# First stage on raw x: centred gate and projection weights, gates ahead of the projections

### What is the reference?

```python
def _ln(x): return (x - mean(x)) / sqrt(var(x) + 1e-5)
xn = _ln(x)                                   # x: 16 x 256 tokens of 128
# attention block on xn
h = _ln(xn) * g1 + b1
q, k, v = h @ Wq + bq, h @ Wk + bk, h @ Wv + bv   # 16 query heads, 4 key/value heads of 8
q, k = rope(q), rope(k)
x1 = xn + softmax(q k^T / sqrt(8), causal, window 32) v @ Wo + bo
attn = x1 + gelu((_ln(x1) * g2 + b2) @ Wf1 + bf1) @ Wf2 + bf2
# experts on xn: 8 experts of width 448, two per token
scores = xn @ gate_w.T
(mult, idx) = route(scores)                   # top 2; a softmax for each, in which an expert counts
                                              # only if (top - score) / max(|score|, top) <= 0.02
y = sum over both experts of mult * (silu(xn @ w1.T) * (xn @ w3.T)) @ w2.T
out = x + attn + y
```

### What does the change do?

The products of the first stage take x itself. Gate and g1-scaled projection weights are first multiplied by the matrix I - 1/128, which subtracts each column's mean, so no mean has to be taken off x. The gates have products of their own, ahead of the projections; their scores lack the factor 1/std, which is put on the pair distances (rsA), and the projections get both factors in the scaling that was there (rsq). Projection groups 0 to 3 stand behind the gates on TensorE, groups 4 to 7 behind the rank products. VectorE takes all statistics first, normalises groups 0 to 2 before the routing and groups 3 to 7 between the one-hot chunks. The load of x comes in eight parts, each group transposed by TensorE as it lands. The transposed x of all groups lies in the buffer of w2, whose load waits for the last projection and now stands ahead of the stores of xn.

```diff
-            for i in range(4):
-                part = slice(4 * i, 4 * i + 4 if i < 3 else NT)
-                sp.dma_start(x_sb[:, part, :], xv[:, part, :]).then_inc(x_in[i], 16)
+            for g in range(GROUPS_A):
+                sp.dma_start(x_sb[:, 4 * g:4 * g + 4, :], xv[:, 4 * g:4 * g + 4, :]).then_inc(x_in[g], 16)
...
+            sp.wait_ge(qkv_psum, GROUPS_A)
+            sp.dma_start(w2_sb, w2).then_inc(w2_in, 16)
             for g in range(GROUPS_A):
                 sp.wait_ge(xn_ready, g + 1)
                 sp.dma_start(xnv[:, 4 * g:4 * g + 4, :], xn_sb[:, 4 * g:4 * g + 4, :]).then_inc(xn_stored, 16)
-            sp.dma_start(w2_sb, w2).then_inc(w2_in, 16)
...
+                nc.gpsimd.tensor_tensor(rs1, vxn, nhalf_sb, ALU.pow).then_inc(var_xn, 1)
+                pool.wait_ge(var_xn, 4)
+                nc.gpsimd.tensor_tensor(rsq, rs1, rsA, ALU.mult).then_inc(rstd_1, 1)
...
-            for g in range(GROUPS_A + 1):
-                if g < GROUPS_A:
-                    if g < 4:
-                        dve.wait_ge(x_in[g], 16)
-                    stats_of_x(g)
-                if g > 0:
-                    normalise(g - 1)
+            EARLY = 3
+            for g in range(GROUPS_A):
+                dve.wait_ge(x_in[g], 16)
+                stats_of_x(g)
+            for g in range(EARLY):
+                normalise(g)
...
-            dve.wait_ge(qkv_kept, GROUPS_A)
+            dve.wait_ge(scores_kept, 2)
...
                 place(c)
+                for g in ((), (3, 4), (5, 6), (7,))[c]:
+                    normalise(g)
...
+                link(nc.vector.tensor_scalar(dist, dist, 0.0, None, ALU.max))
+                nc.vector.tensor_tensor(dist, dist, bc(rsA.rearrange("p (a t b) -> p a t b", a=1, b=1), [P, 2, NT, E]),
+                                        ALU.mult).then_inc(dist_ready, 1)
...
+            dve.wait_ge(bias_psum, 1)
+            nc.vector.tensor_tensor(bqkv_sb, bank[3][:, 0:QKV], bqkv_sb, ALU.add).then_inc(bias_ready, 1)
             dve.wait_ge(bias_ready, 1)
             add_bias(0)
...
-            act.dma_start(ident_sb, ident).then_inc(gate_in, 16)
-            act.dma_start(wqkv_sb, wqkv).then_inc(gate_in, 16)
-            act.dma_start(cols_sb[:, 0:1], g1).then_inc(gate_in, 16)
+            act.dma_start(ident_sb, ident).then_inc(ident_in, 16)
             act.dma_start(wg_sb[:, QKV:QKV + E], gate).then_inc(gate_in, 16)
+            act.dma_start(center_sb, center).then_inc(gate_in, 16)
+            act.dma_start(wqkv_sb, wqkv).then_inc(wqkv_in, 16)
+            act.dma_start(cols_sb[:, 0:1], g1).then_inc(wqkv_in, 16)
             act.dma_start(older_sb, older).then_inc(mask_in, 16)
             act.dma_start(newer_sb, newer).then_inc(mask_in, 16)
-            act.wait_ge(gate_in, 64)
-            nc.scalar.activation(wg_sb[:, 0:QKV], wqkv_sb, ACT.Copy, scale=g1c).then_inc(wqkv_scaled, 1)
-
-
-            def take_xnT(g):
-                act.wait_ge(xnT_psum, g + 1)
-                if some(g - 1):
-                    act.wait_ge(qkv_psum, g - 1)
-                nc.scalar.activation(xnT[:, g % 2, :], bank[g % 2], ACT.Copy).then_inc(xnT_ready, 1)
+
+
+            def take_xT(g):
+                act.wait_ge(xT_psum, g + 1)
+                nc.scalar.activation(xT[:, g, :], bank[g % 2], ACT.Copy).then_inc(xT_ready, 1)
+
+            def keep_scores(h):
+                act.wait_ge(scores_out, h + 1)
+                nc.scalar.activation(sc[:, 16 * h:16 * h + 16, :],
+                                     bank[2 + 4 * h][:, 0:16 * E].rearrange("p (t e) -> p t e", e=E), ACT.Copy).then_inc(scores_kept, 1)
 
             def keep_qkv(g):
                 act.wait_ge(qkv_psum, g + 1)
                 for h in range(2):
                     last = nc.scalar.activation(
                         qkv_sb[:, 4 * g + 2 * h:4 * g + 2 * h + 2, :],
-                        bank[2 + 2 * (g % 2) + h][:, 0:2 * (QKV + E)].rearrange("p (t c) -> p t c", t=2), ACT.Copy)
+                        bank[4 * (1 - g % 2) + h][:, 0:2 * QKV].rearrange("p (t c) -> p t c", t=2), ACT.Copy)
                 last.then_inc(qkv_kept, 1)
 
-            for g in range(GROUPS_A + 1):
-                if g < GROUPS_A:
-                    take_xnT(g)
-                if g > 0:
-                    keep_qkv(g - 1)
+            take_xT(0)
+            act.wait_ge(gate_psum, 1)
+            nc.scalar.activation(wc_sb[:, QKV:QKV + E], bank[3][:, 256 + QKV:256 + QKV + E], ACT.Copy).then_inc(gate_ready, 1)
+            take_xT(1)
+            act.wait_ge(wqkv_in, 32)
+            nc.scalar.activation(wg_sb[:, 0:QKV], wqkv_sb, ACT.Copy, scale=g1c).then_inc(wqkv_scaled, 1)
+            take_xT(2)
+            act.wait_ge(wc_psum, 1)
+            nc.scalar.activation(wc_sb[:, 0:QKV], bank[3][:, 256:256 + QKV], ACT.Copy).then_inc(wc_ready, 1)
+            for g in range(3, GROUPS_A):
+                take_xT(g)
+                if g == 6:
+                    keep_scores(0)
+            keep_scores(1)
+            for g in range(GROUPS_A):
+                keep_qkv(g)
             act.wait_ge(qkv_kept, GROUPS_A)
             act.wait_ge(rstd_1, 1)
             for b in range(B):
                 for t in range(TPB * b, TPB * b + TPB):
-                    last = nc.scalar.activation(qkv_sb[:, t, 0:QKV], qkv_sb[:, t, 0:QKV], ACT.Copy, scale=rs1[:, t:t + 1])
+                    last = nc.scalar.activation(qkv_sb[:, t, 0:QKV], qkv_sb[:, t, 0:QKV], ACT.Copy, scale=rsq[:, t:t + 1])
                 last.then_inc(qkv_scaled, 1)
...
-            def transpose_xn(g):
-                pe.wait_ge(xn_ready, g + 1)
+            def transpose_x(g):
+                pe.wait_ge(x_in[g], 16)
                 if some(g - 1):
-                    pe.wait_ge(xnT_ready, g - 1)
+                    pe.wait_ge(xT_ready, g - 1)
                 for j in range(4):
-                    last = nc.tensor.transpose(bank[g % 2][:, j * P:(j + 1) * P], xn_sb[:, 4 * g + j, 0:D], ident_sb)
-                last.then_inc(xnT_psum, 1)
-
-            def qkv_and_gates(g):
-                pe.wait_ge(xnT_ready, g + 1)
+                    last = nc.tensor.transpose(bank[g % 2][:, j * P:(j + 1) * P], x_sb[:, 4 * g + j, :], ident_sb)
+                last.then_inc(xT_psum, 1)
+
+            def gates(g):
+                pe.wait_ge(xT_ready, g + 1)
+                for j in range(4):
+                    t = (4 * g + j) % 16
+                    last = nc.tensor.matmul(bank[2 + 4 * (g // 4)][:, t * E:(t + 1) * E], xT[:, g, j * P:(j + 1) * P],
+                                            wc_sb[:, QKV:QKV + E], start=True, stop=True)
+                if g % 4 == 3:
+                    last.then_inc(scores_out, 1)
+
+            def qkv(g):
                 if some(g - 1):
                     pe.wait_ge(qkv_kept, g - 1)
                 for j in range(4):
-                    last = nc.tensor.matmul(bank[2 + 2 * (g % 2) + j // 2][:, j % 2 * (QKV + E):(j % 2 + 1) * (QKV + E)],
-                                            xnT[:, g % 2, j * P:(j + 1) * P], wg_sb, start=True, stop=True)
+                    last = nc.tensor.matmul(bank[4 * (1 - g % 2) + j // 2][:, j % 2 * QKV:(j % 2 + 1) * QKV],
+                                            xT[:, g, j * P:(j + 1) * P], wc_sb[:, 0:QKV], start=True, stop=True)
                 last.then_inc(qkv_psum, 1)
 
-            pe.wait_ge(gate_in, 64)
-            transpose_xn(0)
+            pe.wait_ge(ident_in, 16)
+            transpose_x(0)
+            pe.wait_ge(gate_in, 32)
+            nc.tensor.matmul(bank[3][:, 256 + QKV:256 + QKV + E], center_sb, wg_sb[:, QKV:QKV + E], start=True, stop=True).then_inc(gate_psum, 1)
+            transpose_x(1)
+            pe.wait_ge(gate_ready, 1)
+            gates(0)
+            transpose_x(2)
+            gates(1)
             pe.wait_ge(wqkv_scaled, 1)
-            for g in range(1, GROUPS_A + 1):
-                if g < GROUPS_A:
-                    transpose_xn(g)
-                qkv_and_gates(g - 1)
-
-
-            pe.wait_ge(small_in, 16 * N_SMALL)
-            nc.tensor.matmul(bank[7][:, 0:QKV], bc(b1c, [P, P]), wqkv_sb, start=True, stop=True).then_inc(bias_psum, 1)
+            nc.tensor.matmul(bank[3][:, 256:256 + QKV], center_sb, wg_sb[:, 0:QKV], start=True, stop=True).then_inc(wc_psum, 1)
+            for g in range(3, GROUPS_A):
+                transpose_x(g)
+                gates(g - 1)
+            gates(GROUPS_A - 1)
+            pe.wait_ge(wc_ready, 1)
+            pe.wait_ge(xT_ready, GROUPS_A)
+            for g in range(GROUPS_A // 2):
+                qkv(g)
             pe.wait_ge(consts_set, 1)
             pe.wait_ge(pairs_ready, 1)
             flat = asum.rearrange("p t e -> p (t e)")
-            nc.tensor.matmul(bank[6][:, 0:256], tri_sb, flat, start=True, stop=True)
-            nc.tensor.matmul(bank[6][:, 256:512], ones_sb, flat, start=True, stop=True).then_inc(ranks_psum, 1)
```

(45 more changed lines are left out.)

### Where does the old version spend its time?

The page is one execution under the profiler, slowest core; times in us unless marked ns, Lnnn a source line. Parts: engine busy times, 40 slices in busy tenths (PEclk is TensorE's granted clock), DMA queues, the critical chain, the costliest instruction groups (busy, mean ns, idle before and its releaser), DMA issues.

```text
span 444.2 us, 11658 instructions
## 1 busy us (share of the span) xinstructions
PE 386.7 (87%) x3605; PEld 334.6 (75%) x3606; DVE 371.7 (84%) x953; ACT 277.9 (63%) x649; POOL 217.9 (49%) x250
## 2 busy tenths in 40 slices
PE   1951868969999999999999999899979978969876
PEld 1851437959899999999999999899965836656653
DVE  7957654778999999999999989889899799598963
ACT  2577316787677777777777686768648474645222
POOL 4460013537757667666666766766556423030220
PEclk9995556999999999999999999999998979996989
DMA  8890032545665656556656555555406103222201
GB/s 228 221 321 1 0 125 72 177 132 159 179 179 173 205 162 193 171 173 182 190 151 203 167 174 177 165 177 161 144 3 179 48 12 91 78 71 88 55 26 47
DMA packets 56308, 60.65 MB, mean 137 GB/s; under 512 B 22734, under 2 KB 43858, under 8 KB 56144
## 3 DMA queue, kind: packets, MB, share of 16 engines
q1 hardware_dynamic: 50864, 51.14, 38.9%
q0 software_dynamic: 4544, 8.86, 6.5%
q10 hardware_dynamic: 864, 0.20, 0.2%
HBM read 49.82 MB, written 10.81 MB: 137 GB/s over the span
## 4 chain that ended last, share of the span: by engine, by line
PE 69%; DVE 17%; issue 7%; ACT 5%; DMA 1%; POOL 1%; DVEq 0%; ACTq 0%; POOLq 0%
PE bank L1266 13%; PE bank L1283 13%; PE bank L1273 9%; PE bank L1198 6%; PE bank L1296 6%; PE bank L1234 5%; PE bank L1307 4%; PE bank L1169 4%; DVE x_sb L815 2%; PE bank L1257 2%; DVE xn_sb L514 2%; PE bank L1247 1%; DVE rsum L763 1%; DVE stA L504 1%; DMA xsb<-scratch_xn,token 1%
## 5 line engine op out<-in xcount | busy, mean ns | idle before, releaser
L444 POOL DMA_INDIRECT scratch_ys<-ysb,pair x71 | 74.1, 1044 | 74.7 <-ACT ysb L1033 62.5
L437 POOL DMA_INDIRECT xsb<-scratch_xn,token x71 | 74.7, 1052 | 56.7 <-DVE token L627 35.3
L1266 PE MATMUL bank<-xsT,w_sb 128*128 128x128 f32 x568 | 79.3, 283 | 3.6 <-ACT xsT L1027 3.6
L1283 PE MATMUL bank<-w_sb,inter 128*128 x568 | 76.4, 278 | 2.5 <-DVE inter L805 1.2
L1266 PEld LDWEIGHTS bank<-xsT,w_sb 128*128 128x128 f32 x568 | 69.8, 194 | 7.6 <-ACT xsT L1027 4.2
L1283 PEld LDWEIGHTS bank<-w_sb,inter 128*128 128x128 f32 x568 | 69.0, 192 | 5.1 <-issue 4.9
L1273 PE MATMUL bank<-xsT,w_sb 128*128 128x128 f32 x426 | 60.1, 278 | 0.4 <-DVE inter L801 0.4
L1273 PEld LDWEIGHTS bank<-xsT,w_sb 128*128 128x128 f32 x426 | 53.9, 194 | 0.7 <-issue 0.6
L1019 ACT ACTIVATE act<-bank 64x128 f32<-64x128 f32 x71 | 19.0, 268 | 38.8 <-PE bank L1266 36.7
L805 DVE TENSOR_TENSOR inter<-bank,act 128x384 f32<-128x384 f32 x71 | 39.6, 558 | 2.6 <-ACT xsT L1027 0.4
L1198 PE MATMUL bank<-kT,qbd 64*128 64x128 f32 x512 | 37.2, 285 | 3.3 <-DVE S L719 3.3
(11 more groups left out here) (165 smaller groups left out, 818.6 us busy)
## 6 DMA issues: line engine op xcount, KB each, us to landing
w_sb<-in_w SPq DMA_DIRECT2D x71, 448.0 KB, 3.3
w_sb<-scratch_ys SPq DMA_DIRECT2D x16, 256.0 KB, 3.2
scratch_xn<-xn_sb SPq DMA_DIRECT2D x8, 256.0 KB, 4.5
w_sb<-in_w SPq DMA_DIRECT2D x1, 2048.0 KB, 9.0
out_dram<-x_sb SPq DMA_DIRECT2D x8, 256.0 KB, 2.8
scratch_turned<-on SPq DMA_DIRECT2D x15, 128.0 KB
outT<-scratch_turned SPq DMA_DIRECT2D x60, 32.0 KB
xsb<-scratch_xn,token POOLq DMA_INDIRECT x71
```

The costliest lines, as they stand in the source:

```text
L437: nc.gpsimd.indirect_dma_start(xsb[:, j % 3, :], None, xn, bass.IndirectOffsetOnAxis(ap=token[:, j:j + 1], axis=0)).then_inc(slots_in[j % ...
L444: nc.gpsimd.indirect_dma_start(ys, bass.IndirectOffsetOnAxis(ap=pair[:, j:j + 1], axis=0), ysb[:, j % 3, :], None, bounds_check=2 * NTOK - ...
L1266: last = nc.tensor.matmul(h1_bank[i % 3][:, c * P:(c + 1) * P], w13_sb[:, i % 3, c * P:(c + 1) * P], xsT[:, p, :], start=True, stop=True)
L1283: last = nc.tensor.matmul(y_bank[:, 0:D], inter[:, p, c * P:(c + 1) * P], w2_sb[:, ds(at + c * P, P)], start=(c == 0), stop=(c == EC - 1))
```

### How long did it take before?

| | |
|---|---|
| three timed runs | 445.67, 451.13, 451.06 us |
| profiled execution | 446.05 us, span 444.2 us |
| busy: PE, DVE, ACT, POOL | 87%, 84%, 63%, 49% |
| PE busy, first 7 of 40 slices (11.1 us each) | 1 9 5 1 8 6 8 |
| granted clock, same slices, in tenths | 9 9 9 5 5 5 6 |
| moved, same slices, GB/s | 228 221 321 1 0 125 72 |

### Did it help?

The kernel now needs 1.9% more time.

The changed kernel took 454.4 us in the median (453.07 to 461.01, 10 runs) against 447.3 us of the kernel before (444.14 to 451.13, 10 runs); the ratio is 1.0192, with a 95% interval from 1.015 to 1.0233. It is slower by about 8 us; the ratio lies just inside 2%, and its interval reaches beyond. Disturbed executions are left out of the ratios (the trace of the run with the scalings moved is of one, 449.8 us), and those that remain still differ by some us in the long loop, so kernel times are compared by ratios and times in the first stage by traces.

What follows compares the result with a forecast made beforehand. ScalarE's in-order copies and scalings were taken to bound the one-hot start: routing at 19.5 us plus pairs, ranks, late projections, scalings and block gave 45.3 to 46.3 against 45.85 us, so 451.3 us, range 446 to 457.5.

Steps and rivals of the forecast that it cites:

- its sum: Routing start through pairs, ranks, bias, late projections, scalings and block: one-hot products start at 45.3 to 46.3 us against 45.85.
- ScalarE's queue keeps the gain from the one-hot products: Before the row-scaled one-hot block, ScalarE does all eight projection copies and 32 scalings (11.16 us); 9.8 us earlier routing is used up.
- the stage behind it follows unchanged: One-hot products keep 17.3 us at the halved clock; bias addition adds 0.3 us before the first heads; the rest is untouched.
- routing would start at 19.5 us: End of the first stage: first routing reduction at 19.5 us instead of 29.30, 9.8 us earlier.
- ranks and bias: Between the pairs, ready at 25.0 us, and the last four projection groups: put at 1.5 to 2.5 us.
- The term that was mis-sized: First stage, before routing: gate products on the scores' path end near 18.5 us.
- The loads: First stage: about 4.4 MB at 220 to 230 GB/s land near 19.2 us, before routing starts.
- VectorE's statistics and three normalisations: First stage on VectorE, before routing: statistics and three normalisations end near 17.5 us.
- The way to the slower side: Clock falls in the pause before rank products; ranks and four groups take about 6.5 us more, 457 us; slower chance 0.09.
- The price of a full clock in the one-hot products: A full clock in the one-hot products would save some 5 us; with an earlier start needed for faster, chance 0.07.

### Why was the prediction wrong?

The prediction was that nothing would be gained or lost (451.3 us against the 451.06 then measured); the kernel became 1.9% slower (ratio 1.0192, 1.015 to 1.0233, from ten runs each with medians of 454.4 and 447.3 us). That 454.4 lies inside the stated 446 to 457.5 us is owed in part to the kernel before, which the later runs put 4 us lower.

The main cause of the loss is ScalarE's order. The change puts the last four groups of projections behind the rank products, and the 32 scalings of the projections (11.16 us), which need all groups, still stand ahead of the row-scaled one-hot block that the one-hot products need. So these began at 52.4 us, not at 45.9, although VectorE had its part of the first block ready at 42.3 us, 3.5 us sooner than before. With 28 of the scalings moved behind the blocks, and nothing else, they began at 43.8 us, and the kernel took 445.1 us, 0.9965 of the kernel before. The forecast had this order in its sum and expected it to use up the gain, no more; that it became a loss is due to the gates, which ended at 25.9 us, with TensorE at the pace of its half clock (four transposes in 1.09 us, not 0.60), where 18.5 us was forecast.

- **That ScalarE's queue keeps the gain from the one-hot products: right.** The copies and scalings between the late projections and the one-hot block were forecast to stand in front of the products, and did. In all four kernels that kept the scalings there (the changed one and three variants), TensorE waited 13.4 us between its last projection and the first one-hot product; in both that had 28 of them moved it waited 3.7 us.
- **That the stage behind it follows unchanged: right.** The one-hot products took 17.3 us at a granted clock of 0.50, and the bias addition cost 0.3 us. The expert products of the loop's second tile followed 29.5 us behind the first one-hot product in the changed kernel and every variant, so neither the moved normalisations nor the stores of xn nor the load of w2 counted.
- **That routing would start at 19.5 us: wrong, and this is the step that failed.** It started at 26.2 us. The start of the one-hot products was forecast from it as 45.3 to 46.3 us; it came at 52.4. The two misses are 6.7 and 6 to 7 us: the one is the other. From the start of routing to the one-hot products the forecast had 25.8 to 26.8 us, and 26.2 were measured. That this part came out is in part luck, as two of its terms were off against each other: the rank products had to wait 0.9 us for the first projections (31.7 to 32.6 us), which the sum didn't have, and ranks and bias then took 1.2 us, not 1.5 to 2.5.
- **The term that was mis-sized is that for the gates.** I had them end near 18.5 us, without a row for it; eight groups at the durations that transposes and products had in the kernel before from its fourth group on (0.44 and 1.36 us a group) give that, from 4 us on. In the changed kernel TensorE stays at the slow pace to the end of the gates, at 25.9 us: its transposes take 0.24 us, not 0.11, and a group of gates 1.51 us, although it has a fraction of the columns. With gate products of 128 columns instead of 8, four transposes fell from 1.09 us to 0.68 in the fourth group and 0.60 from the fifth on, and routing started at 21.6 us.
- **The loads were put 2 to 3.6 us too early, from their bytes alone.** I had 4.4 MB land at 19.2 us at 220 to 230 GB/s. Where the gates no longer held the routing, it started at 21.2 to 22.8 us, when the last table landed: SyncE issued 28 transfers one behind the other, the last at 17.0 to 18.1 us, and that one took 3.0 to 4.6 us to land. By the forecast's sum, 2 us there alone would have meant some 453 us. VectorE's statistics and three normalisations, put at 17.5 us, ended at 19.5, which cost nothing behind these loads.
- **The way to the slower side was named at the wrong place.** I feared that the clock would fall in the pause before the rank products, at a price of 6.5 us (which adds up to 457.8 us, not to the 457 named). In the changed kernel TensorE was busy up to them, and the first of them took 0.59 us, at a granted clock of 1.00; the slow pace was in the stage before. The clock did fall there in two of the variants with early gates, behind pauses of 3.0 and 5.7 us (granted 0.50 from 27 to 30 and from 27 to 33 us): after the longer one the first rank product took 1.19 us for 0.60 and the four late groups 6.6 us for 5.4, which with the other rank product and the bias is about 2.5 us in all.
- **The price of a full clock in the one-hot products, some 5 us, was my estimate and is not shown by any run.** In the two runs with the scalings moved, the granted clock was 1.00 in the first 1.2 us of these products, and the first chunk of 16 still took as long as the others (4.24 and 4.27 us to the start of the next).

How the two costs share the loss: against the changed kernel the one-hot products started 8.6 us earlier with the scalings moved, 5.2 us with gate products of 128 columns, and 13.6 us with both, where the kernel took 440.4 us, 0.985 of the kernel before. In the start of the stage both are therefore established. In the time, that of the scalings is clear by itself. That of the gates' clock shows in the ratio where the clock was raised ahead of the stage by ten unused products and the gates kept their 8 columns (1.0049, 0.9995 to 1.0102; one-hot products 4.6 us earlier), but not in the run with 128 columns alone (1.0144, 1.005 to 1.0238), whose few executions spread over 7 us. With ten products and 128 columns the ratio was 1.0061, though the one-hot products of the trace started only 1.4 us earlier; so the times don't price the gates' clock to better than some us. What makes the executions spread wasn't tried. About 0.8 of the 7.7 us by which the profiled span grew arise in the loop and are unexplained.

### What carries over to other kernels?

When work is moved behind a wait, follow what stands behind it in the same engine's queue: here 32 scalings of 11.2 us, of which 28 weren't needed yet came along and sat in front of one small block that everyone needed. Taking work off one engine's path is worth only the distance to the next bound; here these were a clock, a table at the end of a queue of 28 loads, which landed at 21 to 23 us, and the scalings, one behind the other. And a duration from the kernel before was taken at the clock of its place there (four transposes took 1.09 us in its first groups, 0.60 later): if the change makes products small or moves them to the start, look up from when on the kernel before had the duration that is used.

### What did the runs show of the hardware?

In the changed kernel being busy didn't bring TensorE to the pace of its full clock. From 4.7 to 25.9 us it had transposes and products of 8 columns, and one product of 192, without a pause, and four transposes took 1.06 to 1.09 us from first to last. With gate products of 128 columns in the same places they took 0.60 us from the fifth group on. Behind ten products of ones they took 0.60 to 0.64 us through all eight groups, with the same small gate products; the granted clock then fell to 0.50 (16 to 22 us), with TensorE busy throughout 12 to 23 us, and the first four groups of projections took 7.89 us for 5.36.

ScalarE kept the order of the program. In the changed kernel the first row-scaled block began at 51.09 us, where the 32 scalings ended, though VectorE's input for it was written by 40.5 us; with 28 of them behind the blocks in the program it began at 42.5 us.

The windows view printed a granted clock of 1.00 for the opening, where the durations are those of the half clock. In the changed kernel:

```profile
12.00:23.00 11.00, 11.00 (x57) 11.00 (x55) 7.05 (x41) 3.18 (x7) 9.71 (x11) 1.00 0.53 143
```

Here the durations of an unchanged operation, the transpose, were the better gauge: the row prints 1.00, and four transposes in the same stretch take 1.09 us, against 0.60 us later in the kernel before.
